# The last mixture of a four-layer kernel: row loads eight blocks ahead, three routing groups, the shared expert's down projection a step later

### What is the reference?

```python
x = hidden_states.reshape(-1, 256)
probs = softmax(x @ gate_w.T)
routing_weights, selected = top_k(probs, 2)
routing_weights = routing_weights / (routing_weights.sum(-1, keepdims=True) + 1e-20)
combine = sum(one_hot(selected, 8) * routing_weights[..., None], axis=1)
out = silu(x @ shared_gate.T) * (x @ shared_up.T) @ shared_down.T
g = einsum('nh,eih->nei', x, expert_gate)
u = einsum('nh,eih->nei', x, expert_up)
y = einsum('nei,ehi->neh', silu(g) * u, expert_down)
out = out + einsum('neh,ne->nh', y, combine)
```

### What was edited?

In the last mixture the queue has 8 row buffers in place of 4 and issues the load of block n+8 ahead of the store of block n; the routing groups are (0,6), (6,12), (12,16) in place of five; within a group the running counts are no longer kept tile by tile on VectorE, TensorE adds up the group's earlier tiles itself and VectorE adds one sum for each group; the shared down projection of a pair comes one step later; and after the last pair its routing comes ahead of its shared product.

```diff
-    GROUPS = [(0, 4), (4, 8), (8, 12), (12, 14), (14, 16)]
+    GROUPS = [(0, 6), (6, 12), (12, B)]
-    RR_, YR = 4, 4
+    RR_, YR = 8, 4
...
-            for n in range(NB + 3):
-                if n < NB:
-                    place[n] = load_rows(n)
-                if n >= 3:
-                    keep(n - 3, place[n - 3])
+            for n in range(RR_):
+                place[n] = load_rows(n)
+            for n in range(NB):
+                if n + RR_ < NB:
+                    place[n + RR_] = load_rows(n + RR_)
+                keep(n, place[n])
... (choose)
-                chained(nc.vector.tensor_tensor(sel[:, a:b], pick[:, 0, a:b], pick[:, 1, a:b], ALU.add))
-                for t in range(a, b):
-                    chained(nc.vector.tensor_tensor(cum[:, t + 1], cum[:, t], sel[:, t], ALU.add))
-                nc.vector.memset(k["scratch"][:, 2:3], 0.0).then_inc(s["chosen"], 1)
+                nc.vector.tensor_tensor(sel[:, a:b], pick[:, 0, a:b], pick[:, 1, a:b], ALU.add).then_inc(s["chosen"], 1)
+                dve.wait_ge(s["chosen"], g + 1)
+                chained(nc.vector.tensor_reduce(rs[:, 5, 0:E], sel[:, a:b].rearrange("p t e -> p e t"), X, ALU.add))
+                nc.vector.tensor_tensor(cum[:, g + 1], cum[:, g], rs[:, 5, 0:E], ALU.add).then_inc(s["counted"], 1)
... (VectorE, order of the pairs)
-            for i in range(NI + 1):
-                if i < NI:
-                    if i < front_shared and i >= 1:
-                        shared_product(i - 1)
-                    stats(i)
+            for i in range(NI):
+                if i >= 1:
+                    shared_product(i - 1)
+                stats(i)
+                if i >= 2:
+                    residual(i - 2)
+                    for g in group_after(i - 2):
+                        place(g)
                 if i >= 1:
                     keep_logits(i - 1)
                     for g in group_after(i - 1):
                         shift(g)
-                if i < NI:
-                    norm(i)
-                if i >= 2:
-                    residual(i - 2)
-                    for g in group_after(i - 2):
-                        place(g)
-                if i == NI:
-                    shared_product(i - 1)
+                norm(i)
                 if i >= 1:
                     for g in group_after(i - 1):
                         choose(g)
-            residual(front_shared - 1)
-            for g in group_after(NI - 1):
-                place(g)
-            blocks()
-            for t in range(front_shared, blocks_at):
+            residual(NI - 2)
+            keep_logits(NI - 1)
+            last = len(GROUPS) - 1
+            shift(last)
+            choose(last)
+            shared_product(NI - 1)
+            place(last)
+            for t in range(NI, blocks_at):
                 shared_product(t)
-                if t > front_shared:
-                    residual(t - 1)
+                residual(t - 1)
+                if t == NI:
+                    blocks()
... (rank, TensorE)
                 for t in range(a, b):
                     nc.tensor.matmul(PLACE[:, t], before[:], sel[:, t], start=True, stop=False)
-                    last = nc.tensor.matmul(PLACE[:, t], every[:], cum[:, t], start=False, stop=True)
+                    for earlier in range(a, t):
+                        nc.tensor.matmul(PLACE[:, t], every[:], sel[:, earlier], start=False, stop=False)
+                    last = nc.tensor.matmul(PLACE[:, t], every[:], cum[:, g], start=False, stop=True)
... (TensorE, order of the pairs)
-                if 1 <= i < NI:
+                if i >= 1:
                     shared_up(i - 1)
-                if i < NI:
-                    project(i)
+                project(i)
+                if i >= 2:
+                    shared_down(i - 2)
                 if i >= 1:
                     logits(i - 1)
-                    if i == NI:
-                        shared_up(i - 1)
                     shared_turn(i - 1)
-                    shared_down(i - 1)
-            for g in group_after(NI - 1):
-                rank(g)
-            for t in range(front_shared, blocks_at):
+            turn_tok(NI - 1)
+            shared_down(NI - 2)
+            logits(NI - 1)
+            shared_up(NI - 1)
+            rank(len(GROUPS) - 1)
+            shared_turn(NI - 1)
+            for t in range(NI, blocks_at):
                 shared_up(t)
-                if t > front_shared:
-                    shared_down(t - 1)
+                shared_down(t - 1)
                 shared_turn(t)
```

More of the change, by code:

```diff
@@ L1600, in mixture3 @@
     STRIDE = B * P
-    GROUPS = [(0, 4), (4, 8), (8, 12), (12, 14), (14, 16)]
+    GROUPS = [(0, 6), (6, 12), (12, B)]
     SHARED_CHUNKS = [(0, P), (P, P), (2 * P, ISH - 2 * P)]
-    RR_, YR = 4, 4
-    front_shared = NI
+    RR_, YR = 8, 4
     blocks_at = 11
@@ L1615, in mixture3 @@
             biased srcT_psum srcT p_psum summed stats mean var rstd tok tokT_psum tokT
-            logit_psum logit_kept lmax shifted exped route chosen rank_psum place placed block_table
+            logit_psum logit_kept lmax shifted exped route chosen counted rank_psum place placed block_table
             scattered g_psum silu shared_h turned_shared shared_hT shared_y residual
-            rows_loaded0 rows_loaded1 rows_loaded2 rows_loaded3 rows_turned rows_copied
+            rows_loaded0 rows_loaded1 rows_loaded2 rows_loaded3 rows_loaded4 rows_loaded5 rows_loaded6 rows_loaded7 rows_turned rows_copied
             block_gu block_silu block_h hidden_turned hidden_copied block_y block_kept
@@ L1640, in mixture3 @@
         count = sb("count", [P, NB])
-        cum = sb("cum", [P, B + 1, E], BF16)
+        cum = sb("cum", [P, len(GROUPS) + 1, E], BF16)
         xk = sb("xk", [P, B, D])
@@ L2105, in rank @@
                     pe.wait_ge(s["place"], 3 * g - 1)
+                if g >= 1:
+                    pe.wait_ge(s["counted"], g)
                 for t in range(a, b):
                     nc.tensor.matmul(PLACE[:, t], before[:], sel[:, t], start=True, stop=False)
-                    last = nc.tensor.matmul(PLACE[:, t], every[:], cum[:, t], start=False, stop=True)
+                    for earlier in range(a, t):
+                        nc.tensor.matmul(PLACE[:, t], every[:], sel[:, earlier], start=False, stop=False)
+                    last = nc.tensor.matmul(PLACE[:, t], every[:], cum[:, g], start=False, stop=True)
                 if b == B:
-                    last = nc.tensor.matmul(TOTAL, every[:], cum[:, B], start=True, stop=True)
+                    for earlier in range(a, b):
+                        nc.tensor.matmul(TOTAL, every[:], sel[:, earlier], start=earlier == a, stop=False)
+                    last = nc.tensor.matmul(TOTAL, every[:], cum[:, g], start=False, stop=True)
                 last.then_inc(s["rank_psum"], 1)
@@ L2174, in _ @@
             keep_busy(nc, k, 0, 3)
-            for i in range(NI + 1):
-                if i < NI:
-                    turn_src(i)
+            for i in range(NI):
+                turn_src(i)
                 if i >= 1:
@@ L2182, in _ @@
                         rank(g)
-                if 1 <= i < NI:
+                if i >= 1:
                     shared_up(i - 1)
-                if i < NI:
-                    project(i)
-                    if i == 0:
-                        keep_busy(nc, k, 0, 14)
+                project(i)
+                if i == 0:
+                    keep_busy(nc, k, 0, 14)
+                if i >= 2:
+                    shared_down(i - 2)
                 if i >= 1:
                     logits(i - 1)
-                    if i == NI:
-                        shared_up(i - 1)
                     shared_turn(i - 1)
-                    shared_down(i - 1)
-            for g in group_after(NI - 1):
-                rank(g)
-            for t in range(front_shared, blocks_at):
+            turn_tok(NI - 1)
[4 more added lines that the diff above has]
+            shared_turn(NI - 1)
+            for t in range(NI, blocks_at):
                 shared_up(t)
-                if t > front_shared:
-                    shared_down(t - 1)
+                shared_down(t - 1)
                 shared_turn(t)
```

### Where does the old version spend its time?

The page is one execution under the profiler, slowest core; times in us unless marked ns, Lnnn a source line. Parts: engine busy times, 40 slices in busy tenths (PEclk is TensorE's granted clock), DMA queues, the critical chain, the costliest instruction groups (busy, mean ns, idle before and its releaser), DMA issues. The chain is left out here.

```text
span 2791.1 us, 49540 instructions
## 1 busy us (share of the span) xinstructions
PE 2333.4 (84%) x18069; PEld 1552.7 (56%) x18069; DVE 1790.1 (64%) x4431; ACT 1527.0 (55%) x2803; POOL 631.4 (23%) x727
## 2 busy tenths in 40 slices
PE   6978999998999877698798789999999986655555
PEld 5745666766666544576566655555555555433333
DVE  6857767664434288575676989999999975300002
ACT  4535666674333266444344589999999972211111
POOL 2214433332221133331331321111111112300004
PEclk9989999999999999899999989999999998755667
DMA  3121111112100210210102346676766650100013
GB/s 146 42 84 38 39 51 52 54 35 86 57 27 12 77 53 23 76 41 19 46 25 68 114 143 117 120 123 111 126 121 119 113 114 30 61 30 30 31 32 100
DMA packets 350767, 194.36 MB, mean 70 GB/s; under 512 B 267824, under 2 KB 344384, under 8 KB 349504
## 3 DMA queue, kind: packets, MB, share of 16 engines
q1 hardware_dynamic: 347456, 182.80, 27.0%
q0 software_dynamic: 3072, 8.39, 0.9%
HBM read 76.44 MB, written 50.20 MB: 45 GB/s over the span
## 5 line engine op out<-in xcount | busy, mean ns | idle before, releaser
L3397 DVE CUSTOM_DVE_ANT_0 arena<-psum,attend_zero,queries_step 128x1024 f32<-128x1024 f32 x512 | 621.8, 1280 | 11.2 <-PE psum L3446 10.8
L3371 ACT ACTIVATE attend_ex<-arena,attend_mx 128x2048 uint16<-128x2048 f32 x256 | 522.2, 2040 | 7.2 <-issue 3.5
L3446 PE MATMUL psum<-keys_turned,queries_ahead 96*128 96x512 bf16 x1024 | 315.7, 390 | 41.9 <-DVE attend_mx L3397 25.0
L3471 PEld LDWEIGHTS psum<-values,attend_pw 128*128 128x128 f16 x4096 | 177.8, 96 | 122.8 <-issue 5.6
L3349 POOL TENSOR_SCALAR attend_mx<-attend_mx 128x1 f32<-128x1 f32 x256 | 73.9, 289 | 569.3 <-DVE attend_mx L3397 569.3
L3462 PE MATMUL psum<-keys_turned,ident_b 96*128 96x512 bf16 x510 | 194.5, 381 | 0.0
L3471 PE MATMUL psum<-values,attend_pw 128*128 128x16 f16 x4096 | 178.5, 170 | 0.2 <-DVE attend_pw L3418 0.2
L3456 PE MATMUL psum<-ident_b,attend_ex 128*128 128x128 bf16 x2128 | 165.5, 221 | 3.9 <-ACT attend_pw L3376 1.9
L1987 DVE TENSOR_TENSOR moe_bh<-moe_bsg,psum 128x176 f32<-128x176 f32 x39 | 13.2, 338 | 238.6 <-ACT moe_bsg L1841 238.6
L3376 ACT COPY attend_pw<-psum 128x512 f32<-128x512 f32 x263 | 159.5, 610 | 12.0 <-PE psum L3456 12.0
L3456 PEld LDWEIGHTS psum<-ident_b,attend_ex 128*128 128x128 bf16 x2128 | 141.9, 98 | 41.0 <-ACT attend_ex L3371 7.4
(11 more groups left out here) (536 smaller groups left out, 5259.3 us busy)
## 6 DMA issues: line engine op xcount, KB each, us to landing
spread_rows<-zeros SPq DMA_DIRECT2D x17, 1024.0 KB, 4.7
arena<-in_moe SPq DMA_DIRECT2D x1, 6344.0 KB, 20.9
residual<-stored_rows SPq DMA_DIRECT2D x48, 128.0 KB, 1.7
queries_turned<-queries_rows SPq DMA_DIRECT2D x16, 384.0 KB, 3.3
queries_ahead<-queries_turned SPq DMA_DIRECT2D x16, 384.0 KB, 4.1
arena<-in_gqa SPq DMA_DIRECT2D x1, 5440.0 KB, 16.9
moe_rows<-spread_rows SPq DMA_DIRECT2D x39, 128.0 KB, 2.0
spread_rows<-moe_yk SPq DMA_DIRECT2D x39, 128.0 KB, 1.7
```

The source lines that it names most:

```text
L3371: nc.scalar.activation(ex[:, u % ER:u % ER + 2], kept[:, u % KR:u % KR + 2], ACT.Exp, bias=mx[:, t % 2, h, 2:3], scale=-1.0, accum_out=sum ...
L3397: nc.vector.tensor_tensor_reduce(kept[:, u % KR], S[:, u % 2], zero[:].to_broadcast([P, UK]), steps[:, t, h:h + 1], 3.0e38, ALU.add, ALU.m ...
L3446: last = nc.tensor.matmul(S[:, u % 2, b * 512:(b + 1) * 512], qt[:, t % 2, h * P:(h + 1) * P], KT[:, c:c + 4, h // 2], start=True, stop=True)
L3471: last = nc.tensor.matmul(O[:, h * HD:(h + 1) * HD], pT[u % ER][:, c], V[:, kc, h * HD:(h + 1) * HD], start=kc == 0, stop=kc == B - 1)
```

### How long did it take before?

| what | value |
|---|---|
| time, median of 3 | 2786.05 us (2783.5 to 2789.41) |
| the profiled execution: time, span | 2792.81 us, 2791.1 us |
| busy share of the span: TensorE, its weight load, VectorE, ScalarE, GpSimd | 84%, 56%, 64%, 55%, 23% |
| granted TensorE clock, mean of the span | 0.917 |
| 2347 to 2431: span, TensorE busy, clock | 84.00 us, 58.73 us, 0.82 |
| 2431 to 2500: span, TensorE busy, clock | 69.00 us, 38.21 us, 0.63 |
| 2500 to 2728: span, TensorE busy, clock | 228.00 us, 130.99 us, 0.60 |
| 2728 to 2791: span, TensorE busy, clock | 63.00 us, 31.12 us, 0.77 |
| 2500 to 2728: share of the DMA engines, rate | 0.10, 31 GB/s |
| last scatter begins; table of blocks written | 2409.80; 2409.65 |

### Did it help?

Faster: a run takes 7.5% less time than it did.

The changed kernel takes 2579.04 us (median of 4 runs, 2575.81 to 2581.51) against 2786.51 us: the ratio is 0.9255 with a 95% interval of 0.9239 to 0.9271, 207 us less.

A forecast was written before the change was run, and what follows sets the result against it. The row load was taken to bound the last mixture's block loop. From 2786 us, 199 off for the loop, 10 off ahead of it and 8 added for stalls, tail unchanged, gave 2585 us, range 2555 to 2640.

The forecast's parts named there:

- The main cause: In the last mixture's 39-block loop, row loads issued behind stores bound the time: 35 waits, 128.8 us of TensorE idle.
- the queue would keep up: In the block loop, a load takes about 1.3 us to issue, and with a store issue stays under 2.7 us.
- The loop: First block to first gather falls from 314 us to 115: 39 x 2.7 = 105, plus 10 for filling and draining.
- The clock: In the block loop, TensorE nearly gapless keeps the clock high, as in the first steps of 2.68 us.
- The rival of a clock that stays low: In the block loop, a step takes about 5 us, the loop 195 + 10, time near 2667 us; chance 1 in 10.
- The front: Ahead of the block loop, fewer short VectorE steps in routing and an earlier start of the last group's scatters save 10 us.
- way to a slower kernel: Loop keeps 8.5 us a block, twelve scatters in one piece delay normalisation 5 to 10 us: about 2794 us; slower: 0.02.
- Stalls that the slow loop hid: Stalls in the last mixture, hidden by the slow loop before, would add 8 us.
- The tail: After the block loop, the gathers and stores stay at 53 us.

The follow-up runs named there:

- the queue's part alone: Kernel before with only eight row buffers and the load of block n+8 ahead of the store of block n: 2570.35 us, ratio 0.9222; again 2574.83 us, 0.9242.

### Why the forecast of 2585 us was right, and where its terms were wrong

In what follows the last mixture is cut into its front (up to the first transpose of sorted rows), its loop over the 39 blocks (up to the first gather) and its tail; the start is all that runs ahead of it.

**The main cause, right.** The forecast said that the row loads bound the loop. Before, the one queue that issues loads and stores had the store of block n-4 ahead of the load of block n, and the down matmuls of block n-4 are the last thing that TensorE does before it needs the rows of block n. So from block 4 on each block was a circle of matmuls, copy of the result, store issue, load issue and landing of the rows, 8.5 us long, with TensorE idle for 128.8 us over 35 blocks. With that order turned round and eight buffers, and nothing else changed, the kernel took 2570.35 us instead of 2785.26: the whole gain. Eight buffers in the old order took 2785.65 us: the buffers are only needed so that the order can be turned. That the queue would keep up was right too, though its price was misread: four loads in 4.14 us are 1.04 us each and not 1.3.

**The loop: forecast 39 x 2.7 + 10 = 115 us, measured 106.1.** The step of 2.68 us was read from the first blocks of the kernel before, where the transposes of the rows took 0.32 us and the gate and up matmuls 1.26; in the steady loop they take 0.22 and 1.19, the step is 2.49 us, and TensorE is busy 76.00 us of 76.00. 39 x 2.49 = 97. The other 9 us are filling, draining, and 3 us of a low clock at the first blocks, of which more below.

**The clock: right, and worth more than its mention.** The forecast took the first blocks' upper clock for the whole loop. With the waits filled by idle matmuls and the old order kept, the kernel took 2712.57 us instead of 2785.94, the mean clock of the loop rose from 0.61 to 1.00 and a block took 6.3 us instead of 8.5. So 2.2 us of the 6.0 saved for each block come from the clock. The 0.60 that the forecast called the lower level is a mean; the lower level is 0.50, at which the block's matmuls ran. The rival of a clock that stays low, 2667 us, did not come to pass: the clock was 1.00.

**The front: forecast 10 us less; this step failed.** The forecast took it from fewer short VectorE steps in the routing and an earlier end of the scatters. The scatters did not end earlier: the last one began 2416.21 - 2291.33 = 124.9 us into the mixture, before it was 2409.80 - 2285.07 = 124.7. Nor did the first block wait for them before: its rows were requested at 2413.25, and TensorE came to them at 2423.23 without a wait. What held TensorE up in the front before were waits for VectorE's additions and products in the shared expert. The change took these waits away and put others in their place (engine, line, releaser: us in total, times, longest us), first before the change, then after:

```profile
PE psum L2137 <- DVE moe_xk L1981: 25.0, 6, 5.9
PE psum L2127 <- DVE moe_hs L1976: 8.2, 2, 7.0
```

```profile
PE psum L2090 <- DVE moe_tok L1903: 20.0, 8, 8.1
PE psum L2109 <- DVE moe_sel L1935: 6.6, 3, 2.4
```

In the trace with the old order and eight unused buffers, the two old waits were 22.0 and 4.0 us. The new ones are for the normalised tokens (1.7 us in all before) and for the chosen experts. The front took 130.3 and 133.7 us in two traces of the changed kernel, between the 128.6 and 138.2 of two traces of the old front, so no gain is shown. The rest of the change by itself, with the queue as before, took 2791.4 us against 2785.26 (ratio 1.0018, 1.0005 to 1.0032). Its front (129.3 us) doesn't show that cost; its start, which no edit touched, was 11.3 us later than before, with 178.1 us at the lower clock instead of 150.2.

Two places of the changed kernel show what the groups of six cost. GpSimd issues such a group as twelve scatters of about 1.26 us in one piece, and the power of the variance of pair 6 (the seventh), which its norm needs, stands behind them. The timeline of the changed kernel's GpSimd (start us, us, engine, line, operation):

```profile
2359.68 1.31 POOL L1766 DMA_INDIRECT spread_rows<-moe_tok,moe_at_i  x1 [0.20 <-issue]
...
2373.94 0.96 POOL L1766 DMA_INDIRECT spread_rows<-moe_tok,moe_at_i  x1 [0.30 <-issue]
2374.91 0.74 POOL L1757 TENSOR_TENSOR moe_sm<-moe_sm,neg_half 128x2 f32<-128x2 f32 x1
```

and of its VectorE:

```profile
2368.26 0.29 DVE L1898 TENSOR_SCALAR moe_sm<-moe_mv 128x2 f32<-128x2 f32 x1
...
2375.69 1.67 DVE L1903 TENSOR_SCALAR moe_tok<-moe_xk,moe_mv,moe_sm 128x256 f32<-128x256 f32 x2 [6.37 <-POOL moe_sm L1757]
```

The variance was there at 2368.6, its power was begun at 2374.9, and the norm waited 6.37 us. Then twenty scatters follow the last pair (the first begins at 2392.11, the last at 2416.21), the row loads go out at 2419.68 behind them, and TensorE reaches the blocks before the rows do:

```profile
2421.63 0.69 PE L2151 MATMUL psum<-ident,moe_rows 128*128 128x128 f32 x2 [2.54 <-DMA moe_rows<-spread_rows]
```

After this wait the first blocks run at a clock of 0.61 (2421.6 to 2430), where with the queue's part alone, whose rows are there in time, it was 1.00 (2422.9 to 2431); the loop takes 106.1 us instead of 103.0. With four groups of four tiles in place of 6, 6 and 4, nothing else changed, the norm's long wait and the 3.1 us were gone and the kernel took 2567.24 us; of the 8.3 us between the two traces 3.0 are loop, 3.0 front, 2.0 start and 0.3 tail. The forecast had priced the delay by the scatters only inside its way to a slower kernel.

**Stalls that the slow loop hid: forecast 8 us, none seen in the steady loop.** TensorE had no gap in 76 us of it. In the whole loop it waited for rows only at the first blocks, 3.1 us in two waits.

**The tail: forecast unchanged, right as far as is known.** The profiled executions show 53.3 us before and 47.7 after, but a kernel with the old order and eight unused buffers had 47.1, so the difference isn't shown to be the change's.

The time came out this close because errors cancelled, and that part was luck: the loop 9 us and the stalls 8 us better than forecast, against a front that gave nothing of its 10 us. The changed kernel took 9 and 5.5 us more than the queue's part alone in two pairs of runs. Of that, 3.1 us are its loop; up to 5.5 us are its later start, in which it had as much or more of the lower clock. Why the clock was lower there is open.

### What carries over to other kernels?

Where one queue issues loads and stores in one order, look at what a load stands behind: here the order, not the number of buffers, made a circle of 8.5 us out of 2.5 us of work. Before a difference of a few us is put down to a change, compare how long the clock was at its lower level in each trace. Make the load ahead of the store by as many steps as cover copy, issue and landing; their 3.5 us fit into two steps of 2.49, and five buffers did what eight did. Count a TensorE wait in a loop at more than its length if the granted clock in the loop is low (here taking away 3.8 us of wait saved 6.0), and when a stage ahead hands over in larger pieces, ask which small instruction stands behind the piece on that engine.

### What did the runs show of the hardware?

Idle matmuls put into the waits made the kernel 73 us faster: 14 of 512 columns for each block, clock 0.61 to 1.00, the block from 8.5 to 6.3 us. With the new order and four buffers, TensorE waited for rows 14 times in 80 us, up to 1.7 us each, and the clock was 0.98. And runs of one kernel in one set spread by up to 12.6 us (2777 to 2790 us for the kernel before), the short ones with the higher mean clock. Single traces ended the same 2285 us of work up to 11.3 us apart, with 147 to 178 us of it at the lower clock; that is more than what most of the smaller parts of this change are worth.
